# Scan of a state-space layer: every other input made by GpSimd, and its first operands three words further on

### What does this kernel compute?

```python
def _L3_conv_ref(x, ln_g, ln_b, W_in, conv_w, conv_b, W_x, W_dt, b_dt, A_log, D_skip, W_out):
    ...
    A = -jnp.exp(A_log)

    def step(h, inp):
        dt_t, b_t, c_t, x_t = inp
        dA = jnp.exp(dt_t[:, :, None] * A)
        h = dA * h + dt_t[:, :, None] * b_t[:, None, :] * x_t[:, :, None]
        y = jnp.einsum('bdn,bn->bd', h, c_t)
        return (h, y)
    h0 = jnp.zeros((B, D_INNER, D_STATE), xin.dtype)
    seq = (dt.transpose(1, 0, 2), Bm.transpose(1, 0, 2), Cm.transpose(1, 0, 2), xin.transpose(1, 0, 2))
    _, ys = jax.lax.scan(step, h0, seq)
    ...
```

### Which lines change?

GpSimd makes the inputs of tiles 1 and 3 (every other unit), VectorE those of tiles 0 and 2. Both read B only after ScalarE's copy of it has been made, the copy standing behind the first decay of the quad's last unit before; `b_copy` is the first operand of GpSimd's product. TensorE spreads the next quad when VectorE has made the input of tile 2. GpSimd makes an input two units ahead. The state buffers in `conv` and the buffer `b_copy` begin three words into their allocations; the second state buffer then begins 3 + 1027 words into its own, where it began at 1024.

```diff
@@ -148,7 +148,9 @@
         pair = sb("pair", [128, H, W], BF16)
         t_buf = sb("t_buf", [128, 3, L])
         pre = sb("pre", [128, DHALVES, TAPS - 1 + L])
-        conv = sb("conv", [128, DHALVES, L])
+
+        conv_from_3 = sb("conv_from_3", [128, DHALVES, TAPS - 1 + L])
+        conv = conv_from_3[:, :, TAPS - 1:TAPS - 1 + L]
         gate = sb("gate", [128, DHALVES, L])
         xc = sb("xc", [128, DHALVES, L])
         bc_work = sb("bc_work", [128, L + HALF])
@@ -178,7 +180,7 @@
 
         c_rep = sb("c_rep", [128, QUADS, L])
         db_u = t_buf
-        b_copy = sb("b_copy", [128, L])
+        b_copy = sb("b_copy", [128, TAPS - 1 + L])[:, TAPS - 1:TAPS - 1 + L]
         states = [conv[:, 0, :], conv[:, 1, :], pre[:, 0, TAPS - 1:TAPS - 1 + L]]
         weighted = probs
         y_gated = dt
@@ -273,8 +275,8 @@
         scan_halves = [(key, m) for key in scan_units for m in range(2)]
         decay_ready = steps("decay_ready", scan_halves)
 
-        input_ready = steps("input_ready", [key for key in scan_units if key[2] < 3])
-        pool_input_ready = steps("pool_input_ready", [key for key in scan_units if key[2] == 3])
+        input_ready = steps("input_ready", scan_units[0::2])
+        pool_input_ready = steps("pool_input_ready", scan_units[1::2])
         b_copied = steps("b_copied", [(hf, q) for hf in range(DHALVES) for q in range(QUADS)])
         state_ready = steps("state_ready", scan_halves)
 
@@ -484,16 +486,26 @@
                 pool.tensor_tensor(pieces[m][:, 2, :], left, pieces[m][:, 1, :], ALU.subtract).then_inc(prep_pool.sem, 1)
 
             def phase_b(j, following):
+                def pool_input(n):
+
+                    hf, q, t = scan_units[n]
+                    tile = hf * 4 + t
+                    if q == 0:
+                        pool.wait_ge(replicated[tile].sem, replicated[tile].at(j, "u"))
+                    if n == 1:
+
+                        pool.wait_ge(g_dve.sem, g_dve.at(j, ("dt", 1)))
+                    pool.wait_ge(b_copied.sem, b_copied.at(j, (hf, q)))
+                    if n >= 3:
+                        pool.wait_ge(state_ready.sem, state_ready.at(j, (scan_units[n - 3], 1)))
+                    pool.tensor_tensor(db_u[:, n % 3, :], b_copy, replica[:, hf, 1, t, :], ALU.mult).then_inc(pool_input_ready.sem, 1)
+
                 for n, key in enumerate(scan_units[:-1]):
                     hf, q, t = key
-                    if t == 1:
-
-                        if q == 0:
-                            pool.wait_ge(replicated[hf * 4 + 3].sem, replicated[hf * 4 + 3].at(j, "u"))
-                        pool.wait_ge(b_copied.sem, b_copied.at(j, (hf, q)))
-                        if n >= 1:
-                            pool.wait_ge(state_ready.sem, state_ready.at(j, (scan_units[n - 1], 1)))
-                        pool.tensor_tensor(db_u[:, (n + 2) % 3, :], replica[:, hf, 1, 3, :], b_copy[:, :], ALU.mult).then_inc(pool_input_ready.sem, 1)
+                    if n == 0:
+                        pool_input(1)
+                    if t % 2 == 1:
+                        pool_input(n + 2)
                     pool.wait_ge(state_ready.sem, state_ready.at(j, (key, 1)))
                     if hf == 0 and t == 0:
                         pool.wait_ge(c_taken.sem, c_taken.at(j, q))
@@ -661,6 +673,14 @@
                     act.activation(c_rep[:, q, :], flat(scores[q % 2]), ACT.Copy).then_inc(c_taken.sem, 1)
 
             def phase_b(j, following):
+                def copy_b(hf, q):
+                    act.wait_ge(b_ready.sem, b_ready.at(j, (hf, q)))
+                    if (hf, q) != (0, 0):
+                        before = hf * QUADS + q - 1
+                        act.wait_ge(pool_input_ready.sem, pool_input_ready.at(j, scan_units[4 * before + 3]))
+                    act.activation(b_copy, flat(b_rep), ACT.Copy).then_inc(b_copied.sem, 1)
+
+                copy_b(0, 0)
                 for n, key in enumerate(scan_units):
                     hf, q, t = key
                     tile = hf * 4 + t
@@ -674,11 +694,8 @@
                             act.wait_ge(state_ready.sem, state_ready.at(j, scan_halves[2 * n + m - 3]))
                         act.activation(decay[(2 * n + m) % 3], replica[:, hf, 0, t, m * HALF:(m + 1) * HALF], ACT.Exp,
                                        scale=minus_a[:, tile * QUADS + q:tile * QUADS + q + 1]).then_inc(decay_ready.sem, 1)
-                    if t == 2:
-                        act.wait_ge(input_ready.sem, input_ready.at(j, key))
-                        if n > 2:
-                            act.wait_ge(pool_input_ready.sem, pool_input_ready.at(j, scan_units[n - 3]))
-                        act.activation(b_copy[:, :], flat(b_rep), ACT.Copy).then_inc(b_copied.sem, 1)
+                        if t == 3 and m == 0 and n + 1 < len(scan_units):
+                            copy_b(*scan_units[n + 1][:2])
                     if following is not None:
                         for step, at in act_prep:
                             if at == n:
@@ -985,8 +1002,7 @@
                 def project_y(hf):
 
                     if hf == 0:
-                        pe.wait_ge(pool_input_ready.sem, pool_input_ready.at(j, last_unit))
-                        pe.wait_ge(b_copied.sem, b_copied.at(j, last_unit[:2]))
+                        pe.wait_ge(input_ready.sem, input_ready.at(j, scan_units[-2]))
                     for m in range(2):
                         pe.wait_ge(y_steps.sem, y_steps.at(j, (f"gated{m}", hf)))
                         last = pe.matmul(turn[:, m, :], p("w_y")[:, hf * C:(hf + 1) * C], y_gated[:, hf, m * HALF:(m + 1) * HALF],
@@ -1008,8 +1024,7 @@
                     if n >= LAG:
                         sum_states_of(n - LAG)
                     if n % 4 == 2 and n < len(scan_units) - 2:
-
-                        pe.wait_ge(b_copied.sem, b_copied.at(j, scan_units[n][:2]))
+                        pe.wait_ge(input_ready.sem, input_ready.at(j, scan_units[n]))
                         spread_b((scan_units[n][1] + 1) % QUADS)
                     if following is not None:
                         for step, at in pe_prep:
@@ -1292,7 +1307,8 @@
                     tile = hf * 4 + t
                     if q == 0:
                         dve.wait_ge(replicated[tile].sem, replicated[tile].at(j, "u"))
-                    dve.wait_ge(b_ready.sem, b_ready.at(j, (hf, q)))
+
+                    dve.wait_ge(b_copied.sem, b_copied.at(j, (hf, q)))
                     if n >= 3:
                         dve.wait_ge(state_ready.sem, state_ready.at(j, (scan_units[n - 3], 1)))
                     dve.tensor_tensor(db_u[:, n % 3, :], replica[:, hf, 1, t, :], flat(b_rep), ALU.mult).then_inc(input_ready.sem, 1)
@@ -1314,7 +1330,7 @@
                     state = states[n % 3]
                     dve.wait_ge(decay_ready.sem, decay_ready.at(j, (key, m)))
                     if m == 0:
-                        ready = pool_input_ready if key[2] == 3 else input_ready
+                        ready = pool_input_ready if key[2] % 2 == 1 else input_ready
                         dve.wait_ge(ready.sem, ready.at(j, key))
                         if n >= 3:
                             dve.wait_ge(weighted_ready.sem, weighted_ready.at(j, scan_units[n - 3]))
@@ -1328,7 +1344,7 @@
                 for n, key in enumerate(scan_units):
                     hf, q, t = key
 
-                    if t == 0:
+                    if n == 0:
                         make_input(n)
                     if n == 0 and not is_last(j):
 
@@ -1336,7 +1352,7 @@
                     scan_half(n, 0)
                     if n == 0 and is_last(j + 1):
                         g_first_sum(j + 1)
-                    if t < 2:
+                    if t % 2 == 1 and n + 1 < len(scan_units):
                         make_input(n + 1)
                     scan_half(n, 1)
 
```

### What does the profiler show before the change?

How to read it: one execution, slowest core, us unless ns; L and a number is a source line. 1 busy time by engine, 2 the same in 40 slices (tenths; PEclk the granted TensorE clock), 3 DMA queues, 4 the chain that set the end, 5 groups by cost and what they waited for, 6 DMA issues and landing times. The chain is left out here.

```text
span 1056.4 us, 14202 instructions
## 1 busy us (share of the span) xinstructions
PE 809.5 (77%) x4796; PEld 370.8 (35%) x4796; DVE 818.8 (78%) x886; ACT 617.7 (58%) x979; POOL 378.6 (36%) x180
## 2 busy tenths in 40 slices
PE   4899989998577778999667779899677667536676
PEld 2465646555112125655311215565412112111111
DVE  0455455868999966679899986596899997789997
ACT  4677747687654527778664535868645442354442
POOL 0010000001688820001378860000177673038785
PEclk9599999999878899999888899999978888758888
DMA  4006100003700700001720340000640000073000
GB/s 199 20 31 157 35 20 2 2 2 139 280 16 30 171 26 1 2 1 42 274 104 30 88 102 20 2 2 1 239 160 1 0 0 20 0 266 132 1 0 20
DMA packets 24891, 69.66 MB, mean 66 GB/s; under 512 B 2416, under 2 KB 7024, under 8 KB 24560
## 3 DMA queue, kind: packets, MB, share of 16 engines
q1 hardware_dynamic: 24816, 68.71, 19.6%
HBM read 53.50 MB, written 15.20 MB: 65 GB/s over the span
## 5 line engine op out<-in xcount | busy, mean ns | idle before, releaser
L675 ACT ACTIVATE bank<-shared,minus_a 128x512 f32<-128x512 f32 x256 | 176.4, 691 | 195.6 <-DVE conv L1325 126.3
L981 PE MATMUL bank<-probs,par 128*32 128x512 f32 x512 | 227.6, 675 | 32.6 <-POOL probs L503 32.3
L503 POOL TENSOR_TENSOR probs<-conv,c_rep 128x1024 f32<-128x1024 f32 x84 | 197.7, 2358 | 104.7 <-DVE conv L1325 95.0
L1133 DVE TENSOR_REDUCE neg_max<-bank 128x1 f32<-128x1024 f32 x128 | 155.8, 1220 | 75.5 <-PE bank L819 47.4
L589 ACT ACTIVATE shared<-bank 128x512 f32<-128x512 f32 x256 | 139.7, 598 | 71.5 <-PE bank L841 71.0
L600 ACT ACTIVATE probs<-bank,neg_max 128x1024 f32<-128x1024 f32 x128 | 143.8, 1123 | 43.6 <-DVE neg_max L1133 41.6
L514 POOL TENSOR_TENSOR u<-dt,xc 128x1024 f32<-128x1024 f32 x4 | 10.8, 2699 | 433.7 <-DVE dt L1282 433.7
L841 PE MATMUL bank<-par,probs 128*128 128x128 f32 x1024 | 141.8, 283 | 9.0 <-ACT shared L589 8.7
L841 PEld LDWEIGHTS bank<-par,probs 128*128 128x128 f32 x1024 | 120.7, 145 | 59.9 <-issue 22.6
L1298 DVE TENSOR_TENSOR t_buf<-shared,bank 128x1024 f32<-128x1024 f32 x96 | 114.8, 1196 | 2.6 <-DMA shared<-scan_dram 2.3
L1325 DVE TENSOR_TENSOR_SCAN conv<-bank,conv,t_buf 128x512 f32<-128x512 f32 x88 | 112.5, 1279 | 4.9
(11 more groups left out here) (176 smaller groups left out, 938.4 us busy)
## 6 DMA issues: line engine op xcount, KB each, us to landing
shared<-scan_dram SPq DMA_DIRECT2D x64, 512.0 KB, 7.5
shared<-parts_dram SPq DMA_DIRECT2D x48, 256.0 KB, 8.3
parts_dram<-bc_work SPq DMA_DIRECT2D x12, 384.0 KB, 2.6
scan_dram<-dt SPq DMA_DIRECT2D x8, 512.0 KB, 5.0
scan_dram<-u SPq DMA_DIRECT2D x8, 512.0 KB, 5.6
shared<-raw_dram SPq DMA_DIRECT2D x1, 3392.0 KB, 13.6
x_in<-x_dram SPq DMA_DIRECT2D x4, 512.0 KB, 6.4
out_dram<-u SPq DMA_DIRECT2D x4, 512.0 KB, 2.7
```

The lines of the kernel that those rows point to most:

```text
L503: pool.tensor_tensor(weighted[:, n % 3, :], states[n % 3], c_rep[:, q, :], ALU.mult).then_inc(weighted_ready.sem, 1)
L675: act.activation(decay[(2 * n + m) % 3], replica[:, hf, 0, t, m * HALF:(m + 1) * HALF], ACT.Exp, scale=minus_a[:, tile * QUADS + q:tile * ...
L981: last = pe.matmul(y_acc[m][t * 32:(t + 1) * 32, :], sum_states, weighted[:, n % 3, m * HALF:(m + 1) * HALF], start=False, stop=(q == QUAD ...
L1133: dve.tensor_reduce(neg_max[:, s:s + 1], flat(scores[s % 2]), AX.X, ALU.max, negate=True).then_inc(max_ready.sem, 1)
```

### How fast was the old version?

| | |
|---|---|
| time, median of 3 (lowest to highest) | 1060.16 us (1057.81 to 1060.64) |
| profiled execution: time, span | 1058.24 us, 1056.4 us |
| VectorE (DVE) busy | 818.8 us (78%) |
| TensorE (PE) busy | 809.5 us (77%) |
| ScalarE (ACT) busy | 617.7 us (58%) |
| GpSimd (POOL) busy | 378.6 us (36%) |
| scan of the last image, 936 to 1056 us: DVE, POOL, PE, ACT busy | 109.43, 87.23, 77.63, 52.92 us |
| copy of B on ScalarE, mean of 8 in the last image | 1024 ns |
| wait of VectorE before the first gating, last image | 1.25 us |

### What was expected?

VectorE was taken to bound the scan: seven quads an image save 1.28 us, the last about 1, so 10 an image, 40 in all; less 10 us given back leaves 30 us saved, so 1030 us, range 1021 to 1052.

### Faster or slower?

The kernel now needs 2.9% less time.

The changed kernel takes 1027.11 us (median of 4, 1025.48 to 1035.04), the kernel before 1059.37 us (median of 4): ratio 0.9711, 95% interval 0.9659 to 0.9763. The profiled execution took 1027.84 us with a span of 1026.0 us.

A forecast was written before the change was run, and what follows sets the result against it.

The forecast's parts named there:

- The pace of the scan: In each image's scan VectorE runs without gaps; one input less cuts its quad from 13.17 to 11.89 us, 40 us in all.
- GpSimd keeps up: In the scan, the three-word shift gives all six GpSimd products a 1.95 us step: 11.7 us a quad, under VectorE's 11.89.
- The rival: In the scan GpSimd's product stays at 2.36 us, limiting quads at about 13.4 us: 8 us more, 1068 us; slower given 0.12.
- What is given back: Losses at the copy, the gating and GpSimd's late running: 2.5 us an image, 10 us over four images.
- The copy of B before the first input: At each image's scan start, ScalarE's copy of B now precedes its first reader: 1 us an image lost.
- The first gating: At the gating, GpSimd's last product now stands behind an input: about 1 us longer an image.
- GpSimd late beside its work for the next image: In the scan, GpSimd runs late while also working for the next image: about 0.5 us an image lost.
- The slack of about 2 us: In the scan, the reordered waits around the copy of B were counted to leave about 2 us of slack.

### Why was the prediction right, and which terms were off?

**Main cause.** The change has two halves, and the larger part of the gain needs both. (A quad is four of an image's 32 units of scan; the gating is VectorE's product of the finished sums with the gate, in mid-scan and at its end.) GpSimd's product of two fp32 tiles of 1024 costs 2.36 to 2.40 us with its first operand at the start of its allocation and 2.00 us with it three words further on; that makes room for a sixth product in a quad. VectorE, which sets the pace, then has one input less to make, and its quad falls from 13.17 to 11.84 us. With only the offsets changed the kernel took 1048.59 us, with only the inputs moved 1074.70 us, with both 1027.11, against 1059.85 before. So moving the inputs costs 14.9 us where a product is dear and gains 21.5 where it is cheap; the offsets by themselves gain 11.3.

**The pace of the scan: right in the last image, and short of the gain in the others.** The prediction had VectorE run without a gap before the change, and took 1.28 us off its quad of 13.17 us for the input at its head, to 11.89; it measured 11.84. The 13.17 were read in the last image. In the first two a quad took 13.37 us before, because VectorE waited up to 0.2 us in it for GpSimd's input, and fell to 11.84 too, 1.53 less. The forecast saving was 40 us. The scans became 33.6 us shorter; with the waits and ends below counted back (7.8 + 6.7 - 4.5) the saving is 43.6.

**GpSimd keeps up: right.** The prediction read the cheap form, 2.01 us, off the one state buffer that already began three words in, and gave all six products its step of 1.95 us, 11.7 us a quad. They took 11.74. With the operands of the input product exchanged, so that an unshifted one came first, the product went back to 2.35 us and the kernel to 1048.02 us: the first operand was the right difference to name. The second state buffer, six words further on than before, was as fast as the first. GpSimd's slack is only 0.1 us a quad.

**The rival: right in kind, too small.** The strongest way to a slower kernel was that the price stays, GpSimd becomes the limit at 13.4 us a quad, and the time is 1068 us. With the offsets taken back it was 13.62 us and 1074.70. The rival had charged only the difference of the quads; GpSimd's lag is also paid at the first gating, where VectorE waited 21.1 us over the four images, against 3.3 before the change.

**What is given back: 2.5 us an image forecast, 10 in all; the terms were mis-sized.**

- The copy of B before the first input, 1 us an image: in the first three images the first half scan starts 1.5 to 1.6 us later after the last step of attention than it did (3.17 us after it in the first, where it was 1.67). In the fourth it starts 1.7 us later after the last step ahead of it; there the profile names a transfer as what VectorE waited for, and the copy had ended 0.5 us earlier. That is 6.3 us in all, where 4 were forecast.
- The first gating, about 1 us an image more: the waits went from 0.78, 0.78, 0.47 and 1.25 us to 2.68, 4.04, 1.7 and 2.66, so 7.8 us over four images, twice the forecast. The cause that the prediction named, that the last product stands behind an input on GpSimd, is seen in the last image: the state that the gating needs was complete at 965.80 us, and its product on GpSimd began at 966.96, behind the input that had begun at 965.00.
- GpSimd late beside its work for the next image, 0.5 us an image: this step failed in its cause and its size. The engine that came late was TensorE. In the first two images it stands in order in front of a projection whose operand isn't made yet (6.57 us idle in the second), and with it the sums and the next spread of B; VectorE waits 2.6 and 4.1 us for the copy, 6.7 us where 2 were forecast. With TensorE's projections of the next image one unit later in its order the kernel took 1019.25 us, 7.9 us less. The slack of about 2 us that the prediction counted for the reordered waits was not enough where this projection stood in front of the spread.
- Left out of the forecast: the end of each scan became shorter. From the last half scan to the second gating the four images took 26.0 us instead of 30.5, 4.5 us less. Most of it is VectorE's own last product, which overlaps GpSimd's last one less: it took 2.31, 2.31, 2.58 and 2.25 us before and 1.82, 1.81, 1.23 and 1.22 after, 3.4 us less.

By the two profiled runs, 43.6 us saved, less 6.3, 7.8 and 6.7 given back, with 4.5 at the ends, leave 27.3 of the 30.4 us by which the span fell; the other 3.1 lie between the scans and were not followed. So it is in part luck that 1030 us came this near to 1027.11: 20.8 us were given back where 10 were forecast, and 11.2 us more were saved than forecast (3.6 in the scans, 4.5 at their ends, 3.1 between them). That VectorE loses one input a quad and GpSimd keeps up with six products is what was right by its mechanism.

With the offsets alone the kernel gained 11.3 us though VectorE's quad in the last image stayed at 13.15 us. Of the 10 us by which the span fell, 6.1 are seen at the first gatings and the ends of the scans, a part of the rest in the short waits for GpSimd's input in the first two images (13.37 to 13.18 us a quad), and what remains is open.

### What carries over to other kernels?

Before work is moved to the slower engine, add up its step by the cheap and by the dear form of its instruction: here the same move gained 21.5 us or cost 14.9, by 0.36 to 0.40 us a product. Two groups of one line in a profile whose means differ (2358 and 2008 ns) are a find: ask what differs in their operands, addresses included. When an engine is made to run closer behind another, look for the places where all of them join (gatings, ends of a phase) and for instructions that stand in order in front of an operand not yet made; 2 us of slack counted for the reordered waits didn't cover them here.

### What did the runs show of the hardware?

GpSimd's fp32 product of two SBUF operands, 128 x 1024, in the scan: 2.35 to 2.40 us with the first operand where it started before the change (the start of an allocation, or 1024 words into it), 2.00 with it three or six words further on. With the first operand at such a start, three words at the second one changed little (2399 and 2352 ns); both moved at once was not tried, and the output always began at the start of an allocation or a multiple of 1024 words into it. Which property of the address makes the difference (a multiple of how many bytes) was not tried either. GpSimd's product u<-dt,xc ahead of each scan, of the same shape, took 2.65 to 2.76 us in the kernel before; it began while VectorE's cast (L1255) was running, so it is not compared with the two prices. The Trainium skill's page "GPSIMD Engine Reference", section "Elementwise — side-by-side cycle accounting", puts a two-input `tensor_tensor` at about 2.6 cycles an element; at its 1.2 GHz that is an estimate of 2.22 us, and the two measured prices lie on both sides of it, so the measurement decides.

VectorE's last product of a scan is the only product of the scan that VectorE makes with both operands in SBUF. It took 2.25 us in the last image before and 1.22 after. These are the two kernels, last image:

```profile
1044.45 2.34 POOL L503 TENSOR_TENSOR probs<-conv,c_rep 128x1024 f32<-128x1024 f32 x1
1045.62 2.25 DVE L1358 TENSOR_TENSOR probs<-conv,c_rep 128x1024 f32<-128x1024 f32 x1
```

```profile
1013.79 2.00 POOL L515 TENSOR_TENSOR probs<-conv_from,c_rep 128x1024 f32<-128x1024 f32 x1
1016.25 1.22 DVE L1374 TENSOR_TENSOR probs<-conv_from,c_rep 128x1024 f32<-128x1024 f32 x1
```

Before, GpSimd's product ended at 1046.79, 1.17 us into VectorE's, and VectorE's ended 1.08 us after that, about its length without company; after, GpSimd's had ended when it began. In the first two images after the change the two still overlap:

```profile
371.14 1.99 POOL L515 TENSOR_TENSOR probs<-conv_from,c_rep 128x1024 f32<-128x1024 f32 x1
372.39 1.82 DVE L1374 TENSOR_TENSOR probs<-conv_from,c_rep 128x1024 f32<-128x1024 f32 x1 [0.22 <-DVE conv_from L1341]
```

VectorE's ends 1.08 us after GpSimd's here too. VectorE's inputs, with one operand in PSUM, took 1.20 us on average while GpSimd's products ran beside them. The Trainium skill's page "SBUF — State Buffer", section "SBUF: two separate sides", states that a VectorE instruction with two SBUF inputs and a GpSimd instruction that reads SBUF can't run together, the first to start holding the shared ports to its end. The trace agrees: in the six overlaps of the kernels before and after VectorE's product ended 1.08 to 1.09 us after GpSimd's, however early it had begun.
